# PE's expert blocks in two loops, Gelu's high halves on ScalarE, the last batch's sums on VectorE

### What is the reference?

```python
def moe(x, W1, b1, W2, b2, gate_W, shared_W, shared_b, gamma, beta):   # x: layernorm(x1)
    probs = softmax(flat @ gate_W); topk_w, topk_idx = top_k(probs, 2)
    combine = ...                                   # weights of the two picks, normed
    out = 0.5 * gelu(flat @ shared_W + shared_b)
    for e in range(8):                              # H = 1024
        h = gelu(flat @ W1[e] + b1[e])
        out = out + combine[:, e:e + 1] * (h @ W2[e] + b2[e])
    return layernorm(out) * gamma + beta

x1 = x + layernorm(attention(layernorm(x)))
return x1 + layernorm(moe(layernorm(x1)))
```

### What was edited?

From the seventh block on, PE's blocks are two loops on the engine (`pe.Fori`) over pairs of blocks, with the parity of the block a constant and its number a register; blocks 0 to 6 and the end stay written out. The loops run i = 4 to 6 and 7 to 18, two blocks each, and the wait for the later blocks' table stands between them. Counts that waits look for are computed from the register. ScalarE writes the high halves, one copy with scale for each pair of Gelu tiles, in place of VectorE. For the last batch VectorE adds beta, and adds x in two halves, in place of GpSimd, and each half has a store of its own.

```diff
-            def up(j, lo, hi):
-                if j == EARLY:
-                    pe.wait_ge(blocks_ready, 2)
-                e = pe.value_load(ej_i[0:1, j:j + 1], min_val=0, max_val=E - 1)
+            def up(j, q, lo, hi):
+                e = pe.value_load(ej_i[0:1, bass.ds(j, 1)], min_val=0, max_val=E - 1)
                 pe.wait_ge(xb_ready, j + 1)
                 for m in range(lo, hi):
-                    if j >= 1:
-                        pe.wait_ge(h_act, NH * (j - 1) + 2 * m + 2)
+                    pe.wait_ge(h_act, past(NH * (j - 1) + 2 * m + 2))
...
+            def second_half(j, q):
+                down(j, q, 0)
+                down(j, q, 1)
+
+            def pair(i):
+                up(2 * i - 1, 1, 0, 4)
+                turn(2 * i, 0, i)
+                second_half(2 * i - 2, 0)
+                up(2 * i, 0, 0, 4)
+                turn(2 * i + 1, 1, i)
+                second_half(2 * i - 1, 1)
...
-            for j in range(3, NB):
-                up(j, 0, 4)
...
-                if j + 1 < NB:
-                    turn(j + 1)
-                down(j - 1, 0)
-                down(j - 1, 1)
...
+            with pe.Fori(4, (EARLY + 1) // 2) as i:
+                pair(i)
+            pe.wait_ge(blocks_ready, 2)
+            with pe.Fori((EARLY + 1) // 2, (NB - 1) // 2) as i:
+                pair(i)
...
@@ gelu, ScalarE
+                    if m == 0 and j >= 2:
+                        a.wait_ge(y_ps, HALVES * (j - 1))
+                    a.wait_ge(h_act, NH * j + 2 * m + 2)
+                    a.activation(hhl[:, j % 2, 2 * m:2 * m + 2, 0, :], h32[:, m % 2, :].rearrange("p (r n) -> p r n", r=2), ACT.Copy,
+                                 scale=tab[:, 1, bass.ds(e, 1)]).then_inc(h_high, 1)
@@ split, VectorE
-                    v.wait_ge(h_act, NH * j + 2 * m + 2)
-                    v.tensor_scalar(o[0], src, tab[:, 1, bass.ds(e, 1)], None, ALU.mult).then_inc(h_high, 1)
@@ tail, VectorE
+            def final_shift():
+                b = B - 1
+                v.wait_ge(tail_gamma, B)
+                v.tensor_tensor(rows(to, b), rows(to, b), lngb[:, 1, :].unsqueeze(1).broadcast_to([P, T, D]), ALU.add).then_inc(tail_gamma, 1)
+
+            def final_sum(k):
+                b = B - 1
+                v.wait_ge(last_normed, T * b + 2 * k + 2)
+                v.wait_ge(tail_done, b + k)
+                o = rows(to, b)[:, 2 * k:2 * k + 2, :]
+                v.tensor_tensor(o, o, x_kept(b)[:, 2 * k:2 * k + 2, :], ALU.add).then_inc(tail_done, 1)
...
+                if s == B:
+                    final_shift()
                 if 0 <= s - 2:
                     outer_stats(s - 2)
```

More of the change, by code:

```diff
@@ L633, in _ @@
                     load_u(b + 2)
-            for b in range(B):
+            for b in range(B - 1):
                 sp.wait_ge(tail_done, b + 1)
                 sp.dma_start(outrows[b], rows(to, b).rearrange("p t d -> p (t d)")).then_inc(stored, 16)
-            sp.wait_ge(stored, 16 * B)
+            for k in range(2):
+                sp.wait_ge(tail_done, B + k)
+                sp.dma_start(out[B - 1].rearrange("(p t) d -> p t d", t=T)[:, 2 * k:2 * k + 2, :],
+                             to[:, (B - 1) * T + 2 * k:(B - 1) * T + 2 * k + 2, :]).then_inc(stored, 16)
+            sp.wait_ge(stored, 16 * (B + 1))
         @block.gpsimd
@@ L774, in add_x @@
                 g.tensor_tensor(rows(to, b), rows(to, b), x_kept(b), ALU.add).then_inc(tail_done, 1)
-            for s in range(B + 3):
+            for s in range(B + 2):
                 if 0 <= s - 3:
                     add_x(s - 3)
-                if 0 <= s - 1 < B:
+                if 0 <= s - 1 < B - 1:
                     add_beta(s - 1)
@@ L930, in count, with turn @@
                 mm.then_inc(counts_ps, 1)
-            def turn(j):
-                pe.wait_ge(gathered[j % 2], 16 * HALVES * (j // 2 + 1))
+            def turn(j, q, n):
+                pe.wait_ge(gathered[q], 16 * HALVES * (n + 1))
                 pe.wait_ge(xb_ready, j)
-                if j == 0:
-                    pe.wait_ge(mixed, NF * B)
-                    pe.wait_ge(prod_ready, 2 * B)
                 for f in range(NF):
@@ L942, in turn @@
                             mm = pe.transpose(PS[4][:, :].bitcast(F16)[:, at0:at0 + P],
-                                              xg[:, j % 2 * HALVES + h, k * D + f * P:k * D + (f + 1) * P], ident[:, :])
+                                              xg[:, q * HALVES + h, k * D + f * P:k * D + (f + 1) * P], ident[:, :])
                 mm.then_inc(xb_turned, 1)
@@ L973, in step @@
                 if s == B - 1:
-                    turn(0)
+                    pe.wait_ge(mixed, NF * B)
+                    pe.wait_ge(prod_ready, 2 * B)
+                    turn(0, 0, 0)
                 if mixing is not None:
@@ L1016, in up, with down @@
                             ws = [W[:, bass.ds(e * WE + (f * 2 + k) * H + (2 * m + r) * P, P)] for k in range(2)]
-                            xs_ = [xbT[:, (j % 2 * NF + f) * 2 + k, :] for k in range(2)]
+                            xs_ = [xbT[:, (q * NF + f) * 2 + k, :] for k in range(2)]
                             mm = mm3(pe, PS[m][:, r * BT:(r + 1) * BT], ws[0], ws[1], xs_[0], xs_[1], f == 0, f == NF - 1)
                     mm.then_inc(h_ps, 1)
[L1021 to L1027, removed]
+            def down(j, q, h):
+                e = pe.value_load(ej_i[0:1, bass.ds(j, 1)], min_val=0, max_val=E - 1)
+                if h == 0:
+                    pe.wait_ge(y_biased, past(j - 1))
                 for m in range(NH):
@@ L1031, in down @@
                     ws = [W[:, bass.ds(e * WE + 2 * NF * H + (m * 2 + k) * D, D)] for k in range(2)]
-                    mm = mm3(pe, PS[5 + j % 2][:, h * D:(h + 1) * D], hhl[:, j % 2, m, 0, h * P:(h + 1) * P], hhl[:, j % 2, m, 1, h * P:(h + 1) * P],
+                    mm = mm3(pe, PS[5 + q][:, h * D:(h + 1) * D], hhl[:, q, m, 0, h * P:(h + 1) * P], hhl[:, q, m, 1, h * P:(h + 1) * P],
                              ws[0], ws[1], m == 0, m == NH - 1)
                 mm.then_inc(y_ps, 1)
+            def second_half(j, q):
+                down(j, q, 0)
+                down(j, q, 1)
@@ L1036, in _ @@
+            def pair(i):
[5 more added lines that the diff above has]
+                second_half(2 * i - 1, 1)
             pe.wait_ge(back, 16 * AWAY)
-            up(0, 0, 4)
-            turn(1)
-            up(1, 0, 4)
+            up(0, 0, 0, 4)
+            turn(1, 1, 0)
+            up(1, 1, 0, 4)
             turn_xf(B - 1, 1)
-            turn(2)
@@ L1042, in _ @@
-            down(0, 0)
+            turn(2, 0, 1)
+            down(0, 0, 0)
             turn_xf(B - 1, 0)
-            down(0, 1)
-            up(2, 0, 2)
+            down(0, 0, 1)
+            up(2, 0, 0, 2)
             shared(B - 1, 0)
-            up(2, 2, 4)
+            up(2, 0, 2, 4)
             shared(B - 1, 1)
-            turn(3)
-            down(1, 0)
+            turn(3, 1, 1)
+            pe.wait_ge(x1_ready, T * B)
+            down(1, 1, 0)
             shared(B - 1, 2)
-            down(1, 1)
+            down(1, 1, 1)
@@ L1053, in _ @@
             shared(B - 1, 3)
-            for j in range(3, NB):
-                up(j, 0, 4)
[L1056 to L1059, removed]
-                if j + 1 < NB:
-                    turn(j + 1)
-                down(j - 1, 0)
-                down(j - 1, 1)
-            down(NB - 1, 0)
-            down(NB - 1, 1)
+            up(3, 1, 0, 4)
+            count(B - 2)
+            turn(4, 0, 2)
+            second_half(2, 0)
@@ new lines, in _ @@
+            up(4, 0, 0, 4)
+            turn(5, 1, 2)
+            second_half(3, 1)
+            up(5, 1, 0, 4)
+            turn(6, 0, 3)
+            second_half(4, 0)
+            up(6, 0, 0, 4)
+            count(B - 1)
+            turn(7, 1, 3)
+            second_half(5, 1)
+            with pe.Fori(4, (EARLY + 1) // 2) as i:
[3 more added lines that the diff above has]
+                pair(i)
+            i = (NB - 1) // 2
@@ L1067, in _ @@
+            up(2 * i - 1, 1, 0, 4)
+            turn(2 * i, 0, i)
+            second_half(2 * i - 2, 0)
+            up(2 * i, 0, 0, 4)
+            second_half(2 * i - 1, 1)
+            second_half(2 * i, 0)
             pe.wait_ge(tail_idents, 2)
@@ L1735, in inner_stats @@
                     v.bn_aggr(mv[:, 0, t, :], st[:, 0, t, :]).then_inc(tail_mean, 1)
+            def final_shift():
[8 more added lines that the diff above has]
+                v.tensor_tensor(o, o, x_kept(b)[:, 2 * k:2 * k + 2, :], ALU.add).then_inc(tail_done, 1)
             def outer_stats(b):
-                v.wait_ge(tail_beta, b + 1)
+                if b == B - 1:
+                    v.wait_ge(tail_gamma, B + 1)
+                else:
+                    v.wait_ge(tail_beta, b + 1)
                 for t in range(T):
@@ L1777, in _ @@
                     outer_factors(s - 2)
+            for k in range(2):
```

(1 more changed line is left out.)

### What did one profiled run look like?

One profiled execution on the slowest core, in us unless ns is written; L12 is line 12 of the kernel. 1 busy time (PEld: TensorE's weight loads), 2 busy tenths in 40 slices (PEclk: granted clock), 3 DMA queues, 4 the chain that ended last, 5 costly groups with the idle time before them and its releaser, 6 DMA issues.

```text
span 847.7 us, 18629 instructions
## 1 busy us (share of the span) xinstructions
PE 724.8 (85%) x5479; PEld 582.7 (69%) x5479; DVE 527.5 (62%) x1392; ACT 366.5 (43%) x669; POOL 314.3 (37%) x380
## 2 busy tenths in 40 slices
PE   4889999999768979967799999999999999995950
PEld 3767787778656868746588777888788778882420
DVE  4478788878755745535565555655656565641894
ACT  2547677667733425213143334343333233320564
POOL 3000545554563113637333223332333233210475
PEclk9789899989977999969899999999999999996985
DMA  7255445732451311111222223232222123107712
GB/s 226 86 187 175 140 139 147 175 82 95 124 175 31 110 51 51 28 51 51 77 88 88 84 95 101 67 92 70 77 78 87 40 51 100 40 20 300 289 75 99
DMA packets 47468, 87.82 MB, mean 104 GB/s; under 512 B 18001, under 2 KB 31634, under 8 KB 45970
## 3 DMA queue, kind: packets, MB, share of 16 engines
q1 hardware_dynamic: 37842, 66.04, 24.0%
q0 software_dynamic: 9536, 20.59, 8.2%
HBM read 54.73 MB, written 31.88 MB: 102 GB/s over the span
## 4 chain that ended last, share of the span: by engine, by line
PE 66%; DVE 17%; issue 8%; DMA 3%; ACT 3%; another core or an unknown queue 1%; POOL 0%; DVEq 0%; POOLq 0%; ACTq 0%; SPq 0%
PE banks L461 17%; PE banks L462 16%; PE banks L463 16%; DVE st L1366 3%; PE banks L842 2%; PE banks L831 2%; PE banks L942 2%; PE banks L867 2%; PE banks L1079 1%; DVE X L1437 1%; PE banks L850 1%; PE banks L885 1%; PE banks L820 1%; PE banks L834 1%
## 5 line engine op out<-in xcount | busy, mean ns | idle before, releaser
L1293 ACT ACTIVATE X<-banks,b1T,tab 128x256 f32<-128x256 f32 x312 | 159.0, 561 | 300.9 <-PE banks L463 192.5
L730 POOL DMA_INDIRECT y_rows<-X,tb x78 | 78.5, 1006 | 295.0 <-DVE X L1690 279.8
L461 PE MATMUL banks<-W,stage 128*128 x624 | 172.7, 277 | 13.6 <-issue 12.4
L463 PE MATMUL banks<-W,stage 128*128 x624 | 172.3, 276 | 9.6 <-issue 9.4
L462 PE MATMUL banks<-W,stage 128*128 x624 | 172.7, 277 | 8.7 <-issue 8.7
L461 PE MATMUL banks<-X,W 128*128 128x256 f16 x624 | 172.2, 276 | 9.1 <-DVE X L1676 7.9
L462 PE MATMUL banks<-X,W 128*128 128x256 f16 x624 | 171.8, 275 | 0.0
L463 PE MATMUL banks<-X,W 128*128 128x256 f16 x624 | 171.7, 275 | 0.0
L1667 DVE TENSOR_SCALAR stage<-X,tab 128x512 f16<-128x512 f32 x156 | 80.7, 517 | 140.6 <-ACT X L1293 129.0
L1669 DVE SCALAR_TENSOR_TENSOR stage<-X,tab,stage 128x512 f16<-128x512 f32 x156 | 118.1, 757 | 5.5
L709 POOL DMA_INDIRECT table<-pay,slot_i x64 | 71.1, 1110 | 54.1 <-PE banks L867 25.4
(11 more groups left out here) (247 smaller groups left out, 1151.8 us busy)
## 6 DMA issues: line engine op xcount, KB each, us to landing
stage<-in_L_ffn_W SPq DMA_DIRECT2D x16, 1024.0 KB
u_rows<-b2b SPq DMA_DIRECT2D x16, 512.0 KB, 3.4
W<-y_rows SPq DMA_DIRECT2D x8, 1024.0 KB, 15.9
X<-in_L_attn_x SPq DMA_DIRECT2D x8, 512.0 KB
xf_rows<-zone SPq DMA_DIRECT2D x8, 512.0 KB, 2.9
b2b<-u_rows SPq DMA_DIRECT2D x8, 512.0 KB, 3.9
W<-u_rows SPq DMA_DIRECT2D x8, 512.0 KB, 11.1
out<-W SPq DMA_DIRECT2D x8, 512.0 KB, 2.6
```

Of the source, the lines that this page charges most:

```text
L461: pe.matmul(o, lh, rh, start=first, stop=False)
L463: return pe.matmul(o, ll, rh, start=False, stop=last)
L730: g.indirect_dma_start(out=y_rows, out_offset=bass.IndirectOffsetOnAxis(ap=tb[:, j % ROWS, h, 1:2], axis=0), in_=y32[:, j % 2 * HALVES + h ...
L1293: a.activation(h32[:, m % 2, r * BT:(r + 1) * BT], PS[m][:, r * BT:(r + 1) * BT], ACT.Gelu, bias=b1T[:, bass.ds(e * NH + 2 * m + r, 1)], s ...
```

### How long did it take before?

| | us |
|---|---|
| median of the runs | 848.14 |
| the profiled execution, its span | 849.49, 847.7 |
| PE busy (share of the span) | 724.8 (85%) |
| VectorE busy | 527.5 (62%) |
| ScalarE busy | 366.5 (43%) |
| GpSimd busy | 314.3 (37%) |
| chain that ended last: PE, VectorE, issue | 66%, 17%, 8% |

### Did it help?

Run time went up by 1.2%.

The change makes the kernel slower: 860.07 us (851.15 to 866.6, 10 runs) against 848.8 us (845.43 to 852.41, 10 runs), a ratio of 1.0121, 95% interval 1.0089 to 1.0153. Ratios and intervals go by the executions in the fast state alone, so they can differ a little from the quotient of the medians (1.0133 here). The profiled execution took 860.03 us, its span is 858.3 us.

What follows compares the result with a forecast made beforehand. The prediction took TensorE (PE) to bound the kernel from about 430 to 750 us. Its terms, 848 + 15 + 1 - 1 - 2.5, gave about 860 us, range 841 to 884.

Steps and rivals of the forecast that it cites:

- PE bounds the blocks and its sequencer is late: Blocks from about 430 to 750 us: PE busy 11.4 of some 12.0 us, the missing 0.6 us its late sequencer.
- Register counts, 15 us: PE's looped blocks: some twelve waits compute counts, 1.2 us a block, 0.5 us exposed, times 30 blocks: 15 us lost.
- Thirteen jumps back, 1 us: Round ends of PE's two loops: thirteen jumps back at 0.1 us each, 1 us lost.
- the first term: Computing wait counts from the register in PE's loops: 0.5 us exposed a block, times 30, 15 us lost.
- The prediction's strongest counter: PE's loops: sequencer hides register work, or resident code ends fetch gaps; about 840 us; chance of faster 0.27.
- High halves moved to ScalarE, 1 us gained: Off the path in steady blocks; around blocks 0 to 5, where VectorE has other work, 1 us gained.
- The end, 2.5 us gained: Last batch: beta wins little, x's last addition in halves on VectorE saves about 2 us, smaller store perhaps 0.5.

### Why the time came out as predicted, and the split did not

**The cause.** PE bounds the expert blocks, nearly all that it waits for there is its own sequencer, and a loop on PE gives the sequencer more to do. With PE's pairs written out again and everything else of the change kept, the kernel went from 1.38% over the kernel before (1.0092 to 1.0185) to 0.29% under it (0.9945 to 0.9997). Both parts of the loop's work cost: with counts computed from a register and no jump it was 0.88% over (1.0051 to 1.0125), with a jump behind each pair and constant counts 0.66% over (1.0034 to 1.0099). In the trace a pair of blocks took 23.61 us with neither, 24.01 with the registers, 24.04 with the jump and 24.34 with both, so that the two are about equal as far as one trace of each can tell, and PE's idle time for its sequencer at the first matmul of a triple grew from 7.0 to 10.9, 14.2 and 17.0 us.

**PE bounds the blocks and its sequencer is late: right.** The prediction read about 0.6 us of idle time in 12 us, with no semaphore late, as the sequencer's. In the traces nearly every such gap stayed "issue", and these gaps grew when nothing but register additions of 32 ns, or nothing but an empty loop, was added.

**Register counts, 15 us: the mechanism right, the size too large.** It was taken that some twelve waits in a block need 0.10 us of sequencer each and that 0.5 us of the 1.2 us shows. The traces with register counts have an addition of 32 ns or a fused register instruction of 37 to 46 ns at these waits, and in exchange two of a block's three separate 51 ns waits fall away. In all the sequencer has 0.66 us more to do in a pair, 0.33 us in a block and not 1.2, and of that 0.40 us a pair or 0.20 us a block shows, more than half. So the work was taken four times too large and its exposed share too small. Times 30 blocks that is 6 us by the trace; by the times of whole runs, 0.88 + 0.29 = 1.17% of 841 us, near 10 us with an interval of some 4 us to each side.

**Thirteen jumps back, 1 us: wrong, and the worst-sized term.** 0.1 us was taken for a jump, without a row. The branch alone holds the sequencer for 208 to 220 ns, and an addition and 68 ns of register work for the new round come with it. Added alone to written-out pairs, one taken jump with the little beside it cost 0.44 us a pair by the trace, 5.7 us for thirteen, and 0.53 us by the runs (0.95% of 841 us over fifteen). The empty loop gave the sequencer about 0.4 us of work and a real round's end and head give it some 0.3 us (208 + 32 + 68 ns), so the real jump may cost a little less. What was too much in the first term was too little in this one: that the sum hit 860 us is luck, two errors that cancel.

**Whether code loading pays for the loops: it does not here.** The prediction's strongest counter was that unrolled code is fetched and a resident body ends the gaps. The loop's body does stay: the code queue moved 26 packets in place of 55, and the trace has none on it between 476 and 755 us. But the written-out kernel with its 55 packets has the fewest gaps, and they stand at fixed places in the block and not where the packets come. The Trainium skill, "Runtime: NRT & Kernel Launch", section "Instruction fetch mechanics", says that loading ahead is mostly hidden in straight code and that a taken branch out of the loaded window waits for a load. The first half agrees with the 55 packets and 23.61 us a pair; the second is not what the jumps of the second loop cost, since nothing was loaded while they ran.

**High halves moved to ScalarE, 1 us gained: nothing seen.** VectorE's work fell by some 2 us a block (from 527.5 to 452.8 us in all). But where the term was put, in the early blocks, PE's waits for VectorE's copy of the turned rows stayed: 7.9 us in the whole trace before and 8.2 us with the pairs written out. In the steady blocks, from 430 us on, PE waited for it 0.7 us before and not at all then. The whole rest of the change gained 2.4 us (0.3 to 4.6) with the pairs written out, and the end has 1.3 us of it.

**The end, 2.5 us gained: about half of it, and in other places.** It was taken that beta on VectorE wins little, that the last addition of x saves 2 us and the smaller last store 0.5 us. From the last batch's gamma to the end, where all of these lie, the span went from 18.3 to 17.0 us, a gain of 1.3. Beta gave 0.6 us: the last statistics began 6.0 us behind the start of gamma in place of 6.7. The store gave 0.5 us: 2.5 us from the last addition to the end in place of 3.0. The addition of x gave only 0.2 us, 8.5 us from the start of those statistics to its end in place of 8.7, although its last half takes 0.69 us in place of 2.34: a collision of VectorE with GpSimd, told in the last section, gave back 1.2 us (2.01 in place of 0.84 us). From PE's last turn to the end the gain is larger, from 107.5 to 104.6 us and to 104.6-105.2 us in the other kernels with this end, but 1.0 to 1.6 us of it lie between that turn and gamma (89.2 us before, 87.6 to 88.2 in the others). No part of the forecast names them, and their cause stays open.

**What stays open.** The two sources do not add up exactly: 0.40 and 0.44 us a pair alone, 0.73 together; and with two pairs in a round, half the jumps, a pair took 24.04 us where some 24.2 would be expected. Part of the first can be that an empty loop holds the sequencer a little longer than a real jump, and a lead that the sequencer gains elsewhere can take up part of either, but this was not separated. The first loop stands apart: the blocks do not begin at some 380 us, as the overview of the kernel has it, but at 259 us, among the last of the attention stage, and this loop ran from 354 to 451 us. The interval from turn 7 to turn 13, in which it lies, varied from 90.2 to 99.1 us without an order (94.7 before, 99.1 after, 94.2 with constants, 90.9 with the loops on another chip), so it says nothing of the first loop. By the prices above its six blocks and two jumps back would make some 2 us of the 4.4 us that this stretch grew by in the trace of the change; the rest is not explained.

### What carries over to other kernels?

Where PE's idle time is "issue" and no wait is late, count what its sequencer does beside the matmuls: an addition for a wait's count and a jump back are small in the trace (32 and 208 ns), but in a stream without slack a good part of them shows, block after block. A loop that shrinks the code does not pay for that when the code was already being loaded in time. And read intervals with care: in the loops the whole loss lay at the jump, though half of it came from the registers. Perhaps a lead of the sequencer that one kind of work uses up shows as a gap at the other; that was not shown, but only each kind alone told the shares.

### What did the hardware show that was not expected?

- A jump alone, in the kernel with an empty loop behind each pair, made the intervals with it 12.51 us and the ones without it 11.53 us, against 11.83 and 11.78 us with no jump at all (means over turns 14 to 37 of the traces): part of the time lost at one place comes back in the next block. By that the even and odd intervals of one trace cannot price a cost.
- On a 128x4 tile of the kernel after, VectorE's multiplication (L1805) took 0.17 us for the batch before the last and 2.01 us for the last one. It began at 850.04 us, while GpSimd's addition of 2.34 us that began at 849.68 us ran, and it ended with it (852.05 against 852.02 us). The Trainium skill, "SBUF — State Buffer", section "SBUF: two separate sides", says that the port pair which VectorE and GpSimd share is an exclusive lock that an instruction of GpSimd, or one of VectorE in a 2-port mode or with two SBUF inputs, holds from its start to its end. The two ends agree with that; in which mode the multiplication ran no run here shows. Not every instruction of VectorE is held: the reciprocal of the same tile (L1803) began at 849.83 us, within the same addition, and took its usual 0.18 us. Before, the same multiplication took 0.84 us for the last batch, from 838.38 us, and also ended with a GpSimd addition, which had begun at 836.86 us. So with the last batch's sums on VectorE this small instruction came to lie under the start of a GpSimd addition where it had met only the end of one, and the 2.01 us lie on the chain that ended last.
- Compare-and-branch on PE took 208 to 220 ns as a median where most were taken, and 76 to 83 ns at the least. The Trainium skill, "Advanced Engine Details and Errata", section "Control Flow Timing", gives about 108 ns; the measurement decides.
